# A conditioned state-space block: the state's factor moved behind the scan, a gelu moved forward, and a split moved to GpSimd

### What does this kernel compute?

```python
mod = t @ Wm + bm
shift_a, scale_a, gate_a, shift_ff, scale_ff, gate_ff = jnp.split(mod, 6, axis=-1)
u = _ln(y) * (1 + scale_a[:, None]) + shift_a[:, None]
Lam = Lam_re + 1j * Lam_im
Lam_bar = jnp.exp(Lam * jnp.exp(log_step))
B_bar = ((Lam_bar - 1.0) / Lam)[:, None] * (B_re + 1j * B_im)
Bu = jnp.einsum('bld,pd->blp', u, B_bar)
# scan over the steps: x_s = Lam_bar * x_(s-1) + Bu_s
a_y = 2.0 * jnp.einsum('blp,dp->bld', xs, C_re + 1j * C_im).real + D_diag * u
y = y + gate_a[:, None] * a_y
scale_c, shift_c = jnp.split(t @ Wc + bc, 2, axis=-1)
y_norm = _ln(y) * (1 + scale_c[:, None]) + shift_c[:, None]
y_mod = y_norm * (1 + scale_ff[:, None]) + shift_ff[:, None]
h = jax.nn.gelu(y_mod @ W1 + b1)
return y + gate_ff[:, None] * (h @ W2 + b2)
```

### What does the change do?

Three things are done.

1. The factor (Lam_bar - 1)/Lam leaves B and goes to C: the state is scanned without it, and as it is constant over the steps, `cT_pair` takes it (with the 2 and the signs, as `c_q`). B is loaded and turned plain, early in the prelude, and copied to `bT`'s even half and `bT_odd`; Lam_bar's two tables (`other_turned`, `same_turned`) are made by VectorE where ScalarE made them; `bT`'s odd half is a product of those tables with B. C is turned plain to `cT`, and multiplied on TensorE by two tables `same_q`, `other_q` that ScalarE makes from `c_q`. Two of the four loads of B go, and C is no longer loaded twice over. In the prelude TensorE's `early_skip_shift(0)` stands ahead of `turn_n(0)`, all four products of `early_skip(0)` come behind `state_carried(0)`, and ScalarE's gate tables come ahead of the sine. ScalarE's table load for gelu (`first_gelu`) stands ahead of `norm1(1)` where it stood behind `norm1(2)`, and `state(0, 0)` stands ahead of `mean1(1)`.
2. In turn 2 ScalarE does the second gelu ahead of `norm2(3)` instead of behind it, as it did in turn 1 alone.
3. The low part of W1 (`low_w1`, 128 x 512) is made by GpSimd behind `skip_tables`; VectorE made it behind `scale_input(3)`.

```diff
             sp.dma_start(wmod[:, 2 * D:6 * D], Wm[:, 2 * D:6 * D]).then_inc(wmod_landed, 16)
-            for table, upper, lower in ((b_swapped, B_im, B_re), (b_parts, B_re, B_im)):
-                sp.dma_start(table[0:P, :], upper).then_inc(b_landed, 16)
-                sp.dma_start(table[P:R, :], lower).then_inc(b_landed, 16)
+            sp.dma_start(b_parts[0:P, :], B_re).then_inc(b_landed, 16)
+            sp.dma_start(b_parts[P:R, :], B_im).then_inc(b_landed, 16)
             load_x(1)
             sp.dma_start(wmod[:, 6 * D:8 * D], Wc).then_inc(wc_landed, 16)
-            sp.dma_start(c_parts[:, 0::2, :], C_re.rearrange("d (o p) -> d o p", o=1).broadcast_to([D, 2, P])) \
-              .then_inc(c_landed, 16)
-            sp.dma_start(c_parts[:, 1::2, :], C_im.rearrange("d (o p) -> d o p", o=1).broadcast_to([D, 2, P])) \
-              .then_inc(c_landed, 16)
+            sp.dma_start(c_parts[:, 0, :], C_re).then_inc(c_landed, 16)
+            sp.dma_start(c_parts[:, 1, :], C_im).then_inc(c_landed, 16)
             load_x(2)
...
                 link(pool.tensor_tensor(lam_bar[:, 1, 1:2], re_im[:, :], re_im[:, :], ALU.add), 2)
-                pool.wait_ge(b_bar_ready, 1)
                 pool.tensor_tensor(carry_part[:, :, :], same_part[:, :].unsqueeze(1).to_broadcast(by_row),
...
                     .then_inc(w_ready, 1)
+            def low_w1():
+                pool.wait_ge(w1_hi_ready, 1)
+                pool.tensor_tensor(w1_lo[:, :], w1_sb[:, :], w1_hi[:, :].bitcast(F32), ALU.subtract) \
+                    .then_inc(w1_split, 1)
             def skip_tables():
...
             skip_tables()
+            low_w1()
             shift_x(2)
...
             note(dve.scalar_tensor_tensor(s1, s2[:, 1:2], f4, s2[:, 0:1], ALU.mult, ALU.add))
-            note(dve.tensor_tensor(ratio_re, lam_re, inv_norm2, ALU.mult))
-            link(dve.tensor_tensor(ratio_im, lam_im, inv_norm2, ALU.mult))
+            note(dve.scalar_tensor_tensor(ratio_re, lam_re, inv_norm2, c_sign[:, :], ALU.mult, ALU.mult))
+            link(dve.scalar_tensor_tensor(ratio_im, lam_im, inv_norm2, c_sign[:, :], ALU.mult, ALU.mult))
             note(dve.scalar_tensor_tensor(decay, s1, f_power, power, ALU.mult, ALU.add))
...
             half_sq, cos, cos_m1, num_re, t1, t2 = (cell() for _ in range(6))
-            q_re, minus_q_im, signed_q_im = (cell() for _ in range(3))
+            c_q_re, c_minus_q_im = c_q[:, 0:1], c_q[:, 1:2]
             lam_bar_re, lam_bar_im = lam_bar[:, 0, 0:1], lam_bar[:, 1, 0:1]
...
             dve.wait_ge(lam_bar_ready, 1)
+            dve.wait_ge(other_ready, 1)
+            dve.tensor_scalar(other_turned[:, :], other_all[0:R, :], lam_bar_im[0:R, :], None, ALU.mult) \
+               .then_inc(turned_ready, 1)
+            dve.wait_ge(chain, count["chain"])
+            dve.tensor_tensor(lam_bar_re, decay, cos, ALU.mult).then_inc(lam_bar_ready, 1)
+            note(dve.scalar_tensor_tensor(num_re, decay_m1, cos, cos_m1, ALU.mult, ALU.add))
             note(dve.tensor_tensor(t1, lam_bar_im, ratio_im, ALU.mult))
             link(dve.tensor_tensor(t2, lam_bar_im, ratio_re, ALU.mult))
-            dve.tensor_tensor(lam_bar_re, decay, cos, ALU.mult).then_inc(lam_bar_ready, 1)
-            link(dve.scalar_tensor_tensor(num_re, decay_m1, cos, cos_m1, ALU.mult, ALU.add))
-            link(dve.scalar_tensor_tensor(minus_q_im, num_re, ratio_im, t2, ALU.mult, ALU.subtract))
-            note(dve.tensor_scalar(signed_q_im, minus_q_im, sign[:, :], None, ALU.mult))
-            note(dve.scalar_tensor_tensor(q_re, num_re, ratio_re, t1, ALU.mult, ALU.add))
-            dve.wait_ge(b_landed, 4 * 16)
-            dve.wait_ge(chain, count["chain"])
-            link(dve.tensor_scalar(b_bar_part[:, :], b_swapped[:, :], signed_q_im[0:R, :], None, ALU.mult))
-            dve.scalar_tensor_tensor(b_bar[:, :], b_parts[:, :], q_re[0:R, :], b_bar_part[:, :],
-                                     ALU.mult, ALU.subtract).then_inc(b_bar_ready, 1)
-            def low_w1():
-                dve.wait_ge(w1_hi_ready, 1)
-                dve.tensor_tensor(w1_lo[:, :], w1_sb[:, :], w1_hi[:, :].bitcast(F32), ALU.subtract) \
-                   .then_inc(w1_split, 1)
+            dve.wait_ge(lam_bar_ready, 2)
+            dve.wait_ge(ident_ready, 1)
+            dve.tensor_scalar(same_turned[:, :], ident[0:R, 0:R], lam_bar_re[0:R, :], None, ALU.mult) \
+               .then_inc(turned_ready, 1)
+            dve.scalar_tensor_tensor(c_minus_q_im, num_re, ratio_im, t2, ALU.mult, ALU.subtract).then_inc(q_ready, 1)
+            dve.scalar_tensor_tensor(c_q_re, num_re, ratio_re, t1, ALU.mult, ALU.add).then_inc(q_ready, 1)
             def split_b2():
...
             raw1(1)
+            state(0, 0)
             mean1(1)
-            state(0, 0)
             raw_stats_of(0, 2, [0, 1])
...
             mean1(2)
-            split_b2()
             gate_state(0)
...
             scale_input(2)
+            split_b2()
             raw_stats_of(0, 3, [3])
...
             scale_input(3)
-            low_w1()
             low_v(1)
...
             nc.scalar.activation(scale1T[:, :], p_y[0][:, NB:2 * NB], ACT.Identity, bias=1.0).then_inc(modT_ready, 1)
+            act.wait_ge(bT_odd_zeroed, 1)
+            act.wait_ge(bT_plain_in_psum, 1)
+            nc.scalar.copy(bT_odd[:, 1, :], p_y[1][:, even]).then_inc(bT_ready, 1)
+            nc.scalar.copy(bT[:, even], p_y[1][:, even]).then_inc(bT_ready, 1)
+            act.wait_ge(mod_b_in_psum, 1)
+            nc.scalar.copy(gate_a[:, :], p_h[0][:, 0:D])
+            nc.scalar.copy(shift_ff[:, :], p_h[0][:, D:2 * D])
+            nc.scalar.copy(d_rows[:, :], p_h[0][:, 2 * D:3 * D]).then_inc(gate_a_ready, 1)
             act.wait_ge(angles_ready, 1)
...
             nc.scalar.activation(d_diag[:, :], ident[:, :], ACT.Identity, scale=d_col[:, :]).then_inc(d_diag_ready, 1)
+            act.wait_ge(cT_plain_in_psum, 1)
+            nc.scalar.copy(cT[:, :], p_y[0][0:R, 0:D]).then_inc(cT_plain_ready, 1)
             norm1(0)
-            act.wait_ge(lam_bar_ready, 2)
-            act.wait_ge(other_ready, 1)
-            nc.scalar.activation(other_turned[:, :], other_all[0:R, :], ACT.Identity, scale=lam_bar[0:R, 1, 0:1]) \
-              .then_inc(turned_ready, 1)
-            nc.scalar.activation(same_turned[:, :], ident[0:R, 0:R], ACT.Identity, scale=lam_bar[0:R, 0, 0:1]) \
-              .then_inc(turned_ready, 1)
-            act.wait_ge(mod_b_in_psum, 1)
-            nc.scalar.copy(gate_a[:, :], p_h[0][:, 0:D])
-            nc.scalar.copy(shift_ff[:, :], p_h[0][:, D:2 * D])
-            nc.scalar.copy(d_rows[:, :], p_h[0][:, 2 * D:3 * D]).then_inc(gate_a_ready, 1)
             act.wait_ge(mod_c_in_psum, 1)
...
             nc.scalar.copy(shift_c[:, :], p_h[1][:, 3 * D:4 * D]).then_inc(ff_tables_ready, 1)
+            act.wait_ge(b1_in_psum, 1)
+            nc.scalar.copy(b1_col[:, :], p_y[0][:, D:D + NF])
             act.wait_ge(bT_in_psum, 1)
-            nc.scalar.copy(bT_odd[:, 1, :], p_t2[:, even]).then_inc(bT_ready, 1)
-            nc.scalar.copy(bT[:, :], p_t2[:, 0:2 * R]).then_inc(bT_ready, 1)
+            nc.scalar.copy(bT[:, odd], p_y[1][:, odd]).then_inc(bT_ready, 1)
+            act.wait_ge(q_ready, 1)
+            nc.scalar.activation(other_q[:, :, :], other_all[0:R, :].unsqueeze(1).to_broadcast([R, 2, R]), ACT.Identity,
+                                 scale=c_q[0:R, 1:2]).then_inc(q_tables_ready, 1)
+            act.wait_ge(q_ready, 2)
+            nc.scalar.activation(same_q[:, :, :], ident[0:R, 0:R].unsqueeze(1).to_broadcast([R, 2, R]), ACT.Identity,
+                                 scale=c_q[0:R, 0:1]).then_inc(q_tables_ready, 1)
             act.wait_ge(shift_state_in_psum, 1)
...
             act.wait_ge(cT_in_psum, 1)
-            nc.scalar.activation(cT_pair[even, 0:D], p_y[0][even, 0:D], ACT.Identity, scale=c_sign[even, :])
-            nc.scalar.activation(cT_pair[odd, D:2 * D], p_y[0][odd, 0:D], ACT.Identity, scale=c_sign[odd, :])
-            nc.scalar.copy(b1_col[:, :], p_y[0][:, D:D + NF]).then_inc(cT_ready, 1)
+            nc.scalar.copy(cT_pair[even, 0:D], p_y[0][even, 2 * D:3 * D])
+            nc.scalar.copy(cT_pair[odd, D:2 * D], p_y[0][odd, 2 * D:3 * D]).then_inc(cT_ready, 1)
+            nc.scalar.activation(first_gelu[:, :], ones[0:1, 0:1], ACT.Gelu_apprx_tanh)
+            norm1(1)
             nc.scalar.copy(gate_ff[:, :], p_h[1][:, D:2 * D]).then_inc(gate_ff_ready, 1)
+            act.wait_ge(mod_a_in_psum, 1)
+            nc.scalar.copy(shift1[:, :], p_y[1][:, 0:D])
+            nc.scalar.activation(scale1[:, :], p_y[1][:, D:2 * D], ACT.Identity, bias=1.0).then_inc(skip_parts_ready, 1)
+            act.wait_ge(w1_landed, 16)
+            nc.scalar.copy(w1_hi[:, :], w1_sb[:, :]).then_inc(w1_hi_ready, 1)
+            norm1(2)
             act.wait_ge(b2_landed, 32)
...
             nc.scalar.copy(b2_hi[32:33, :], b2_rows[32:33, :]).then_inc(b2_hi_ready, 1)
```

(82 more changed lines are left out.)

### What does the profiler show before the change?

One profiled execution on the slowest core, in us unless ns is written; L12 is line 12 of the kernel. 1 busy time (PEld: TensorE's weight loads), 2 busy tenths in 40 slices (PEclk: granted clock), 3 DMA queues, 4 the chain that ended last, 5 costly groups with the idle time before them and its releaser, 6 DMA issues.

```text
span 103.5 us, 2070 instructions
## 1 busy us (share of the span) xinstructions
PE 96.7 (93%) x669; PEld 84.0 (81%) x669; DVE 77.5 (75%) x303; ACT 54.5 (53%) x121; POOL 65.2 (63%) x118
## 2 busy tenths in 40 slices
PE   3997989999999999999789999999999999999990
PEld 3894479798596989788678898989798989888990
DVE  5298886998798899999379977976695489908062
ACT  0602939794285233882777295649547352373700
POOL 2976478645974998799979897896949704000000
PEclk9999999999999999999999999999999999999999
DMA  1678991000000000200200020002001100020202
GB/s 34 146 213 212 330 306 59 6 3 0 3 0 0 0 6 3 101 0 0 101 6 0 0 101 0 0 0 103 5 0 41 60 0 0 9 101 0 101 25 76
DMA packets 4889, 5.57 MB, mean 54 GB/s; under 512 B 1160, under 2 KB 2702, under 8 KB 4879
## 3 DMA queue, kind: packets, MB, share of 16 engines
q1 hardware_dynamic: 4460, 5.25, 15.7%
q10 hardware_dynamic: 290, 0.20, 0.7%
q0 software_dynamic: 128, 0.00, 0.1%
HBM read 3.35 MB, written 2.10 MB: 53 GB/s over the span
## 4 chain that ended last, share of the span: by engine, by line
PE 71%; DVE 12%; POOL 8%; ACT 3%; issue 3%; POOLq 0%; DVEq 0%
PE p_y L1021 20%; PE p_h L986 6%; PE p_t L867 6%; PE p_h L987 5%; PE p_h L990 5%; PE p_h L983 4%; PE p_bc L949 3%; DVE raw_stats L450 3%; POOL rstd L289 3%; PE p_bc L903 3%; PE p_bc L920 2%; PE p_bc L921 2%; PE p_bc L962 2%; PE p_bc L871 2%; PE p_bc L1021 2%
## 5 line engine op out<-in xcount | busy, mean ns | idle before, releaser
L790 ACT ACTIVATE h<-p_h,b_col 128x512 f32<-128x512 f32 x32 | 21.7, 685 | 28.0 <-PE p_h L990 24.3
L1021 PE MATMUL p_y<-w_sb,h 128*128 128x128 f32 x232 | 30.6, 277 | 1.0 <-ACT h L790 1.0
L1021 PEld LDWEIGHTS p_y<-w_sb,h 128*128 128x128 f32 x232 | 28.1, 192 | 1.8 <-ACT h L790 1.5
L289 POOL TENSOR_TENSOR rstd<-var_eps,minus_half 128x4 f32<-128x4 f32 x16 | 16.8, 1048 | 0.2
L765 ACT ACTIVATE n<-x_sb,norm_bias,rstd 128x128 f32<-128x128 f32 x32 | 13.2, 483 | 1.0 <-POOL norm_bias L294 1.0
L986 PE MATMUL p_h<-v_hi,w_lo 128*128 128x512 f32 x28 | 12.3, 439 | 0.0
L987 PE MATMUL p_h<-v_hi,w_hi 128*128 128x512 f32 x28 | 11.0, 394 | 0.0
L990 PE MATMUL p_h<-v_lo,w_hi 128*128 128x512 f32 x28 | 11.0, 394 | 0.0
L775 ACT ACTIVATE n<-y,norm_bias,rstd 128x128 f32<-128x128 f32 x20 | 8.2, 482 | 2.7 <-POOL norm_bias L294 2.7
L321 POOL TENSOR_TENSOR skip<-skip_part,x_shifted 128x512 f32<-128x512 f32 x6 | 7.6, 1274 | 2.1 <-DVE w L638 1.3
L283 POOL TENSOR_SCALAR var_eps<-mean_var 128x4 f32<-128x4 f32 x16 | 3.8, 240 | 8.1 <-DVE mean_var L457 7.5
(11 more groups left out here) (224 smaller groups left out, 200.9 us busy)
## 6 DMA issues: line engine op xcount, KB each, us to landing
x_sb<-in_x_dram SPq DMA_DIRECT2D x8, 256.0 KB, 4.7
out_dram<-y SPq DMA_DIRECT2D x7, 256.0 KB, 2.0
w_sb<-in_L_cond_W_dram SPq DMA_DIRECT2D x2, 256.0 KB, 4.5
wmod<-in_L_cond_Wm_dram SPq DMA_DIRECT2D x1, 256.0 KB, 3.5
out_dram<-y SPq DMA_DIRECT2D x4, 64.0 KB, 1.5
wmod<-in_L_cond_Wm_dram ACTq DMA_DIRECT2D x1, 128.0 KB, 2.4
wmod<-in_L_cond_Wc_dram SPq DMA_DIRECT2D x1, 128.0 KB, 3.1
cond_sb<-in_cond_dram ACTq DMA_DIRECT2D x1, 64.0 KB, 1.9
```

What stands on the lines that cost most here:

```text
L289: pool.tensor_tensor(rstd[k][:, c, :], var_eps[k][:, c, :], minus_half[:, :], ALU.pow) \
L790: nc.scalar.activation(h[:, c % 2, f, :], p_h[f % 2][:, :], ACT.Gelu_apprx_tanh, bias=b1_col[:, f:f + 1]).then_inc(h_ready, 1)
L1021: ins = pe.matmul(ff_bank[:, j * D:(j + 1) * D], h[:, c % 2, f, j * NB:(j + 1) * NB], w2_sb[:, f, :], start=False, stop=ends)
```

### What were the times without the change?

| what | before |
|---|---|
| time, median of 3 runs | 106.39 us (106.22 to 106.63) |
| the profiled execution's own time | 105.23 us |
| its span | 103.5 us |
| granted TensorE clock | 1.0 |
| TensorE matmuls busy | 96.7 us (93%) |
| TensorE weight loads busy | 84.0 us (81%) |
| VectorE busy | 77.5 us (75%) |
| GpSimd busy | 65.2 us (63%) |
| ScalarE busy | 54.5 us (53%) |
| chain that ended last | PE 71%, DVE 12%, POOL 8%, ACT 3%, issue 3% |

### What did the forecast say?

The prediction took the serial chain that makes b_bar to bound the kernel in the prelude. From 106.4 us it took 1.6 us for the prelude, added 0.1 us and took off 0.1 us: 104.8 us, range 104.1 to 105.9 us.

### What happened to the run time?

Change in run time: +0.94%.

| what | before | after |
|---|---|---|
| time, median of 20 runs each on the same chips | 105.96 us (105.40 to 106.63) | 106.93 us (106.15 to 107.64) |
| ratio, with its 95% interval | | 1.0094 (1.0065 to 1.0123) |
| the profiled execution's own time, its span | 105.23 us, 103.5 us | 107.58 us, 105.8 us |
| TensorE matmuls busy | 96.7 us | 100.3 us |

The change made the kernel 0.9% slower.

A forecast was written before the change was run, and what follows sets the result against it.

The forecast's parts named there:

- the serial chain that makes b_bar on VectorE: In the prelude: the chain ends at 13.37 us and bounds the kernel; VectorE, having waited 1.02 us, adds the first z at 16.18 us.
- the forecast 1.8 us on the first z: In the prelude: with the factor out of b_bar's chain, the first z comes at about 14.4 us, 1.8 us earlier.
- 1.6 us were forecast: Behind the prelude: the first output and first layer norm move by 1.6 us, and most of it should reach the end.
- the two skip products that moved behind the carry: In the prelude: two skip products that then stood behind the carry give back 0.1 to 0.2 us.
- bT waits for Lam_bar alone: In the prelude: B is turned while the scalars are made, so uT starts near 12.8 us instead of 13.30.
- The gelu and the split of W1: Behind the prelude: the early gelu gains 0.1 us at most; the split on GpSimd, 1.27 us there, costs 0.1 us.
- The wait of 0.97 us for the gelu: In turn 2: the early gelu removes it, but TensorE would then wait for the z that VectorE starts at 52.87 us.
- what the prelude loses or gains does reach the end: Behind the prelude: TensorE is busy nearly without a gap to 36 us, so most of the 1.6 us should reach the end.

### Why was the prediction wrong?

- **The main cause.** The prediction forecast 104.8 us, and the change took 106.93 us where the kernel before took 105.96 us. The change took work off VectorE in a stretch whose bound is TensorE, and put work on TensorE there. With the change TensorE is busy for all 14.00 us between 7 and 21 us of the profiled execution, and its products wait for no other engine. The kernel before, given only TensorE work that the change adds (the plain turn of B and two products of 64 rows, 0.64 us), went from 106.02 to 107.10 us, ratio 1.006 (1.0011 to 1.011); the change itself had 1.0094 (1.0065 to 1.0123). That run keeps the turn of b_bar, 0.12 us, which the change drops. How much of the loss is instead ScalarE's new order is open, as said below.

- **The step that failed: what bounds the prelude.** The prediction named the serial chain that makes b_bar on VectorE, from a trace in which VectorE waited 1.02 us for what hung on it. Even there TensorE took b_bar at 13.73 us, 0.36 us after it was ready, straight behind other products. That execution took 105.23 us; its TensorE reached the higher level at 5.4 us. In six of the eight profiled executions without added fillers that came only at about 10 to 12 us, though TensorE's list up to 7.4 us is the same in all. With the prelude of before and a late rise (the kernel with the gelu and the split moved alone) b_bar is ready at 13.63 us, and TensorE, busy with the products ahead of it, takes it at 14.98 us: VectorE's part of the chain had 1.35 us of slack. From 7 us to the first output TensorE's products there waited only once, 0.47 us for the copy of bT; that the change takes away, and its two added products take 0.64 us. So the forecast 1.8 us on the first z did not come; in the profiled execution after it was 1.5 us later. Like against like, with a late rise in both, the first gate came at 19.91 us without the change and at 20.87 us with it.

- **The same step at the higher level: a term mis-sized.** With ScalarE's list freed (the sine and the first layer norm ahead of all that waits for TensorE's parameter products) and the pace high from 5.4 us the first z was 1.3 us earlier than before, but the first output only 0.6 us and the whole span 0.4 us, where 1.6 us were forecast. TensorE's products went without a wait from C's load at 9.49 us to the first output. The sum priced the two skip products that moved behind the carry, and left out the turn of B and the products that put the factor into C. It also started from 106.4 us, the median of three runs; twenty gave 105.96 us.

- **A second step that failed: "bT waits for Lam_bar alone".** It waited for TensorE's list: the tables of Lam_bar were ready at 14.09 us, and TensorE took the second of them at 15.95 us. Lam_bar itself came later too, as it waits for the sine, and the change puts the sine, d_diag, the copy of cT and the first layer norm behind TensorE's parameter products in ScalarE's list. The sine ran at 12.57 us (9.59 us before). What this order costs is not settled. With the sine alone moved ahead the median stood 0.38 us above before instead of 0.97 us, and the ratio was 0.9991 (0.9944 to 1.0037); with the layer norm freed as well, also 0.38 us, ratio 0.998 (0.9926 to 1.0033). That would make the order 0.6 us of the loss by medians and all of it by ratios; but in the two profiled executions TensorE took 6.75 us from its last parameter product to the first output with the sine late and with the sine early. Freeing ScalarE did not bring the forecast gain in either measure.

- **That TensorE's list is what remains** was shown by taking work off it: with ScalarE's list freed, the kernel without turn 0's skip products (about 1.9 us of TensorE; the output misses their term) took 105.32 us instead of 106.53 us, ratio to before 0.9925 (0.9891 to 0.996) instead of 0.998 (0.9926 to 1.0033), and its stretch from the last parameter product to the first output was 1.24 us shorter. Without freeing ScalarE the same removal brought 0.8 us by the medians; TensorE then waited for the normalized input.

- **What held.** The gelu and the split of W1, priced at 0.1 us each in opposite directions, together measured 106.43 us against 106.43 us. The wait of 0.97 us for the gelu became one of 1.18 us for z. And what the prelude loses or gains does reach the end: 2.2 us at the first gate, 2.3 us at the end of the two profiled executions.

- **Not settled.** Why the rise comes at 5.4 us in some executions and 10 to 12 us in most was not tried, nor whether the change's longer list makes it later. That the change would pay if it came early in every run rests on one trace of each kernel (0.95 us less from the first turn to the first output with twelve more fillers ahead); the times with fillers were too few. The change without its two added products was not run, and neither were its smaller moves by themselves (`first_gelu`, `state(0, 0)`, and `split_b2`, which the diff puts behind `scale_input(2)`).

The granted clock on the page read full throughout; the levels are read here from equal products (0.38 and 0.63 us long, 0.22 and 0.43 us from start to start). The Trainium skill (TensorE: Matmul & The Clock Gate, Part 1: The HAM clock gate) states that the lower level is the default and that activity releases the higher one; the traces agree, with the lower level first in all of them. The same section of the Trainium skill states that the moment of the rise varies by 500 ns either way from run to run; here it lay at about 5.4 us and between 11 and 12 us in two executions with the same prelude, and the measurement decides.

### What carries over to other kernels?

Before a chain is called the bound, look whether the next engine takes its result at once: here TensorE took b_bar 0.36 us after it was ready in the trace that the forecast was read from, and 1.35 us after in a later one. Hold the profiled execution's time against the spread of the timed runs, too: here 105.23 us stood below all 20 of them. Equal products with two durations tell which level of TensorE's clock a stretch had, where a clock column does not. And in an in-order list each operation moved ahead of another gives it its own waits: the sine, behind table copies that hang on TensorE, ran 3 us later than before (12.57 and 9.59 us).

### What did the runs show of the hardware?

The moment at which TensorE's pace doubled lay between 5.4 and 12 us in executions with the same list up to 7.4 us, with TensorE at work from 1.58 us on; equal products of 2 x 128 columns took 0.63 us (0.43 us from start to start) ahead of it and 0.38 us (0.22 us) behind it. In two executions with the same prelude the first gate came at 18.65 us with the rise at 5.4 us and at 19.91 us with the rise between 11 and 12 us, 1.26 us later. The timed runs spread by about as much (105.40 to 106.63 us before, 106.15 to 107.64 us after); that the rise makes this spread is not shown.
